# The second centring of a convolution stage on a residual split in two rounded-fp32 halves

### What does this kernel compute?

```python
x = x + _L1_conv_ref(_ln_c(x), L1_conv_weights, L1_conv_real_scaling_factor)   # 3x3 conv, weights' signs, per-channel factor
t = _to_tokens(x)
t = t + _L1_ffn_ref(_ln_t(t), ...)                                              # starts with the second norm

def _ln_c(v, eps=1e-06):   # _ln_t is the same over channels of a token, eps=1e-05
    m = jnp.mean(v, axis=1, keepdims=True)
    s = jnp.var(v, axis=1, keepdims=True)
    return (v - m) / jnp.sqrt(s + eps)
```

### Which lines change?

The second norm's centring takes the tile of `X` as two tiles: `x_hi`, a copy of `X` rounded to fp32r by ScalarE, and `x_lo`, the difference `X - x_hi`, made by GpSimd. Two one-pass matmuls with a rounded copy of the centring matrix accumulate in the same PSUM buffer. `x_hi` and `x_lo` have one buffer each. ScalarE makes `x_hi` after the first norm's square and before the second norm's seed; GpSimd makes `x_lo` after the low half of the first norm's square and before the low half of the padded input.

```diff
+            CENR = sbuf(ctx, "centre_r", [P, P], F32R)
+            x_hi = sbuf(ctx, "x_hi", [P, TW], F32R)
+            x_lo = sbuf(ctx, "x_lo", [P, TW], F32R)
...
                     def centre4(n, m):
-                        pe.wait_ge(x3_done, n + 1)
-                        ln4.pe_centre(pe, n, m, tile(X, n))
+                        pe.wait_ge(x_lo_done, n + 1)
+                        wait(pe, ln4.normed, n - 1)
+                        xc = ln4.xc[:, m % 2, 0:TW]
+                        pe.matmul(xc, CENR[:], x_hi[:], start=True, stop=False)
+                        pe.matmul(xc, CENR[:], x_lo[:], start=False, stop=True).then_inc(ln4.centred, 1)
...
                 def _(act):
                     act.activation(AVGR[:], AVG[:], ACT.Copy).then_inc(average_ready, 1)
+                    act.activation(CENR[:], CEN[:], ACT.Copy).then_inc(centre_ready, 1)
+
+                    def split_x(n):
+                        act.wait_ge(x3_done, n + 1)
+                        wait(act, ln4.centred, n)
+                        act.activation(x_hi[:], tile(X, n), ACT.Copy).then_inc(x_hi_done, 1)
 
                     def step(n, m):
                         if exists(n + LEAD):
                             ln3.act_square(act, n + LEAD, m + LEAD)
+                        if exists(n - 1):
+                            split_x(n - 1)
                         if exists(n - 2):
                             ln4.act_seed(act, n - 2, m, 1)
...
                 def _(pool):
+                    def split_x(n):
+                        pool.wait_ge(x_hi_done, n + 1)
+                        wait(pool, ln4.centred, n)
+                        pool.tensor_tensor(x_lo[:], tile(X, n), x_hi[:].bitcast(F32), ALU.subtract).then_inc(x_lo_done, 1)
 
                     def step(n, m):
                         if exists(n + LEAD):
                             ln3.pool_square_lo(pool, n + LEAD, m + LEAD)
+                        if exists(n - 1):
+                            split_x(n - 1)
                         if exists(n - 1) and exists(n + LEAD - 1):
                             lo3(n + LEAD - 1, (m + LEAD - 1) % V)
```

More of the change, by code:

```diff
@@ L1364, in build @@
                 sem(ctx, "p5_" + s) for s in ("consts", "signed", "zeroed", "pad_hi", "pad_lo", "conv", "x3"))
-            average_ready = sem(ctx, "p5_average")
+            average_ready, centre_ready = sem(ctx, "p5_average"), sem(ctx, "p5_centre")
+            x_hi_done, x_lo_done = sem(ctx, "p5_x_hi"), sem(ctx, "p5_x_lo")
             stored = [sem(ctx, f"p5_stored{b}") for b in range(2)]
@@ L1438, in _ @@
                     pe.wait_ge(zeroed, 8)
+                    pe.wait_ge(centre_ready, 1)
                     every_step(pe, step)
@@ L1465, in _ @@
                     every_step(act, step)
+                    split_x(NT - 1)
                     ln4.act_seed(act, NT - 2, 0, 1)
```

### What does the profiler show before the change?

The page is one execution under the profiler, slowest core; times in us unless marked ns, Lnnn a source line. Parts: engine busy times, 40 slices in busy tenths (PEclk is TensorE's granted clock), DMA queues, the critical chain, the costliest instruction groups (busy, mean ns, idle before and its releaser), DMA issues. The chain is left out here.

```text
span 2487.7 us, 39033 instructions
## 1 busy us (share of the span) xinstructions
PE 2076.9 (83%) x10920; PEld 1042.4 (42%) x10920; DVE 1459.4 (59%) x3131; ACT 1330.6 (53%) x2445; POOL 1021.8 (41%) x1050
## 2 busy tenths in 40 slices
PE   8867566673999991499999989999889999749996
PEld 3432233332333330255555533333368878513332
DVE  6861578887444441166666634444358788617888
ACT  6640243341555550277777745555456666428885
POOL 3430221220766667311111167777446666302222
PEclk9988887675999996699999999999989999869998
DMA  6658532334444451355555424444101111123332
GB/s 198 218 142 175 125 96 68 93 97 124 102 114 110 116 123 46 99 138 140 139 141 140 137 60 90 91 97 106 33 19 38 40 39 37 37 61 97 111 110 72
DMA packets 174830, 249.97 MB, mean 100 GB/s; under 512 B 56035, under 2 KB 145604, under 8 KB 171524
## 3 DMA queue, kind: packets, MB, share of 16 engines
q1 hardware_dynamic: 151812, 216.08, 33.5%
q0 software_dynamic: 22912, 32.61, 5.1%
HBM read 164.34 MB, written 84.24 MB: 100 GB/s over the span
## 5 line engine op out<-in xcount | busy, mean ns | idle before, releaser
L1244 ACT ACTIVATE hidden<-hidden_psum,b 128x896 f32<-128x896 f32 x384 | 365.9, 1003 | 301.6 <-PE hidden_psum L1116 300.1
L1116 PE MATMUL hidden_psum<-tokens,w 64*128 64x448 f32 x1536 | 344.2, 567 | 29.6 <-PEq L844 29.2
L1298 DVE SCALAR_TENSOR_TENSOR weighted<-y_psum,b,w_bc 128x448 f32<-128x448 f32 x192 | 131.3, 684 | 385.9 <-PE y_psum L1131 385.9
L170 PE MATMUL ln_xc<-X,centre 128*128 128x448 f32 (+1 forms) x448 | 235.9, 612 | 114.2 <-DVE X L698 95.0
L1131 PE MATMUL y_psum<-hidden,w 128*64 128x448 f32 x1536 | 330.6, 552 | 0.0
L1257 ACT ACTIVATE hidden<-hidden_psum,block_weights 128x256 f32<-128x256 f32 x560 | 219.7, 474 | 178.0 <-PE hidden_psum L1180 177.9
L1029 POOL DMA_INDIRECT scr_sorted<-moved_rows,position x256 | 253.0, 988 | 78.0 <-issue 73.5
L1047 POOL DMA_INDIRECT moved_rows<-scr_sorted_out,position x256 | 251.8, 983 | 79.8 <-issue 77.4
L210 ACT ACTIVATE ln_r<-ln_var,eps 128x448 f32<-128x448 f32 x224 | 142.1, 634 | 245.4 <-PE ln_var L195 127.2
L1116 PEld LDWEIGHTS hidden_psum<-tokens,w 64*128 64x128 f32 x1536 | 133.7, 188 | 212.7 <-issue 106.9
L1039 POOL DMA_DIRECT2D scr_sorted_out<-block_rows_out x140 | 75.5, 539 | 344.9 <-DVE block_rows_out L1330 338.7
(11 more groups left out here) (200 smaller groups left out, 3430.3 us busy)
## 6 DMA issues: line engine op xcount, KB each, us to landing
w_bc<-scr_wtok SPq DMA_DIRECT2D x48, 896.0 KB, 9.5
block_weights<-in_pair_w SPq DMA_DIRECT2D x140, 258.5 KB, 2.8
scr_xn<-xn SPq DMA_DIRECT2D x80, 224.0 KB, 1.9
tokens_plus_y<-scr_xn SPq DMA_DIRECT2D x56, 224.0 KB, 2.7
out<-out_tile SPq DMA_DIRECT2D x56, 224.0 KB, 2.4
X<-in_x SPq DMA_DIRECT2D x6, 1792.0 KB, 7.9
scr_sorted<-zero SPq DMA_DIRECT2D x56, 165.0 KB, 2.9
block_rows<-scr_sorted SPq DMA_DIRECT2D x140, 66.0 KB, 2.5
```

Of the source, the lines that this page charges most:

```text
L170: pe.matmul(self.xc[:, b, 0:TW], CEN[:], x, start=True, stop=True).then_inc(self.centred, 1)
L1116: mm = pe.matmul(hp[:, s % 2, a, 0:TW], w1[rows_of, s * P:(s + 1) * P], S[rows_of, b, :], start=True, stop=True)
L1244: act.activation(hs[:, k % (2 * CH0)], hp[:, k % 2, :, 0:TW], ACT.Gelu, bias=b1[:, e, c:c + 1])\
```

### How fast was the old version?

| | before |
|---|---|
| time, median of 3 runs | 2494.31 us (2487.6 to 2503.15) |
| profiled execution's own time / its span | 2489.85 us / 2487.7 us |
| PE / PEld busy, share of the span | 83% / 42% |
| DVE / ACT / POOL busy, share of the span | 59% / 53% / 41% |
| convolution matmuls, first to last start | 1815.4 to 2153.9 us |
| granted TensorE clock, mean of the span | 0.913 |

### What did the forecast say?

The prediction took a three-engine loop of 6.5 us a tile, 6.6 to 6.7 with jitter, as the bound. Growing 0.5 to 0.6 us a tile, 28 to 34 us in all, gave 2525 us, range 2508 to 2545.

### Did it help?

Slower: a run takes 0.74% more time than it did.

The changed kernel takes 2512.61 us (median of 6 runs, 2506.32 to 2518.76), the kernel before 2494.06 us beside it: a ratio of 1.0074, with a 95% interval of 1.0056 to 1.0092. It is 18.5 us slower: a small difference, but clear of the noise.

What follows compares the result with a forecast made beforehand.

Steps and rivals of the forecast that it cites:

- TensorE bounds the stage before the change: Convolution stage: TensorE busy in all 84 us, about 6.1 us a tile; cheaper centring saves 0.34 us a tile, 19 us in all.
- The new halves close a loop: Second norm's centring: the wait for x_lo closes a loop through three engines, 6.5 us a tile against TensorE's 5.8 us work.
- the prediction's sum: Loop of the second centring: ScalarE 2.95 us, GpSimd twice 1.35 us, matmuls and hand-overs, together 6.5 us a tile.
- Jitter in five hand-overs: Loop of the second centring: jitter raises 6.5 us a tile to 6.6 to 6.7; stage grows 28 to 34 us.
- its likeliest case, over 1% slower: Whole kernel: slower by over 1%, chance 0.60; within 1% had 0.36, faster by over 1% 0.04.
- The other side: Second centring: ScalarE runs ahead, x_lo is ready in time, the loop does not close: 2475 us; no separate chance given.
- A lower granted clock: TensorE in the convolution stage: its new idle time could lower the clock and add to the loss; no size given.

### Why was the prediction right in direction and loop, and too high in size?

**The main cause.** The kernel became 18.5 us slower because the new subtraction on GpSimd, `x_lo`, sits in a chain of work that TensorE has to wait for, and that chain is longer than TensorE's own work. With `x_lo` left out of the kernel and TensorE's work as changed, the time was 0.994 of the kernel before; with `x_lo` made, and read by nothing, 1.0015; with the centring also waiting for it, which is the change, 1.0074. The convolution stage took 321.8, 341.9 and 359.6 us in these three, and 338.5 us before the change: 16.7 us saved by TensorE, 20.1 us lost by making `x_lo` (in the trace, by the padded input's low half standing behind it in GpSimd's queue), and 17.7 us lost by the wait of the second centring. By the medians of whole runs these two losses are 17.9 us and, from the ratios, some 15 us. How the loss divides between them holds for this order of taking them away.

**TensorE bounds the stage before the change, and two passes in place of four save 0.34 us a tile, 19 us in all.** Right: without the subtraction the stage fell by 16.7 us, and a tile took 5.76 to 5.81 us where it had taken 6.07 to 6.10. The Trainium skill ("FP8 and Floating Point Precision", section "TensorE Precision Notes") counts four passes for a true fp32 product; the trace comes near it, with about 0.75 us for the old centring, 3.7 times the pitch of a one-pass matmul, and 0.41 us for the two one-pass matmuls.

**The new halves close a loop through TensorE, ScalarE and GpSimd: the second centring, ScalarE's squares, GpSimd's two subtractions, and the next second centring.** Right. The links of one step measured 0.41 + 2.97 + 0.14 + 1.27 + 1.36 + 0.31 = 6.46 us, that tile's time; the mean of the stage was 6.51 us, just the prediction's sum. A part of that is luck, as two misses cancel: GpSimd's two links were reckoned at 2.80 us with the hand-over and took 2.63, the matmuls' at 0.61 us and took 0.72. With ScalarE making its half before the first norm's square, which lengthens the loop, the kernel went from 1.0074 to 1.0133 of the kernel before; with both engines making their halves first, it went down to 1.0012. With GpSimd alone making its half first it stayed at 1.0075, since another chain took over: in two tiles it runs through the convolution, the second norm's variance, ScalarE's seeds and squares of both norms and `x_hi`, and GpSimd's `x_lo` and square's low half, 12.86 us, 6.43 us a tile. The extra work beside a four-pass centring that doesn't wait for it cost 3.8 us: beside TensorE's 6.1 us a tile it was nearly hidden, beside TensorE's 5.76 us it was not.

**Jitter in five hand-overs makes the sum of 6.5 us into 6.6 to 6.7 us.** This step failed, and it is the step that made the time too high. There was no jitter to add: the second centrings followed each other by 6.46 to 6.55 us all through the stage, 6.51 us on average, as the sum without it has it. TensorE waits about 0.6 us a tile, not 0.8, and the stage grew by 21 us, not 28 to 34. The forecast of 2525 us lay 12 us above the measured 2512.61 us, and its likeliest case, over 1% slower, did not come.

**The other side: if x_lo were ready in time, TensorE's saving would stand and the time would be 2475 us.** This failed too. With the wait for `x_lo` taken out and `x_lo` still made, the time was 1.0015 of before, not the 0.992 that 2475 us would be. The prediction looked at the matmul that reads `x_lo` and not at what stands behind `x_lo` on GpSimd. That second chain spans two tiles: a convolution and the second norm's variance, ScalarE's seeds and squares of both norms, and GpSimd's low half of the square, `x_lo` and low half of the padded input, which the convolution two tiles on waits for. It summed to 12.46 us, 6.2 us a tile, hidden in the changed kernel by the 6.51 us of the first. It is why the kernel in which the centring no longer waited for `x_lo` stopped at about the time of the kernel before.

**A lower granted clock from TensorE's idle time.** It did not come: over the whole stage it was 0.99 before and 0.99 after, and 1.00 in its middle in both.

What stays open: the two-tile chains were read from the traces and were not taken apart by a further run; in none was `x_lo` made behind the padded input's low half. The kernel with both orders changed (1.0012) was held back by VectorE's slowed product, which took 1037 ns on average instead of 634, by GpSimd's queue, or by both. In its trace GpSimd waited for VectorE before the padded input's low half in 44 steps, and TensorE waited for the square's low half; no run separates them there.

### What carries over to other kernels?

When work is taken from the busiest engine by giving a new operation to an idle one, ask two things of each new operation: what does the engine that was relieved now wait for, followed once round until it comes back to itself; and what stands behind the new operation in its own queue. Sum each such chain from one timeline, hand-overs included, divide by the steps that it spans (the chains here span one or two), and compare it with the busiest engine's own work: the longest set the time here, with nothing to add for jitter. An engine with nearly 40% of idle time (GpSimd was busy 52 of 84 us before) may still have no free place in its order.

### What did the runs show of the hardware that was not expected?

VectorE's product of two SBUF tiles took 0.62 us alone and up to 1.59 us when it started just after a GpSimd subtraction of the same size. GpSimd's side varied too: the low half of a square took 1.16 us when it began with 0.14 us or less of that product still to run, and 1.32, 1.40 and 1.56 us with 0.30, 0.38 and 0.54 us of it left. In the last three it ended 1.02 us after VectorE's product did, as if it had waited for its end. VectorE's rounding copy to `pad_hi` met GpSimd as well: 0.57 us on average before the change, 0.81 and 0.84 us with only GpSimd's and only ScalarE's order changed. Reordering two engines moved the mean of the first from 634 to 1037 ns, and the mean of the second, in another order, from 1358 to 1156 ns, without any change to the operations. VectorE was busy 67 of 84 us before the change and 76 of 84 us with both orders changed.
